# The opening of a fused attention and gated-FFN layer: order of the loads, and which engine normalises, squares and rotates

## The chip, the cores and the metric

One core of one Trainium2 chip. The metric is the device time of one execution in microseconds. Five engines run side by side: PE (TensorE, matmuls), ACT (ScalarE), DVE (VectorE), POOL (GpSimd) and SP (SyncE, which here only issues DMAs). DMAs are issued from SP's and from ACT's queue.

## The reference

```
xn  = layernorm(x)                                  # x: 1 x 2048 x 256, no learned scale
q,k,v = xn @ Wq + bq, xn @ Wk + bk, xn @ Wv + bv    # 16 query heads, 4 key/value groups, 16 wide
q,k = rope(q / (|q| + 1e-6) * alpha * 4), rope(k / (|k| + 1e-6))
y   = causal_softmax(q k^T / 4) v                   # a group serves 4 heads
gate, up = split(xn @ ternary(w_gate_up)^T)         # 2 x 1024
h   = silu(gate) * up
out = x + (y @ Wo + bo) + rms_norm(h) @ ternary(w_proj)^T
```

## The kernel before

The 2048 rows of x are 16 blocks of 128 rows; four blocks make a chunk of 512 rows. Three stages follow one another.

**Opening.** SP loads x chunk by chunk, then `bo`, `alpha`, the rope tables `cost` and `sint`, `wo`, and the first piece of the FFN weights (L341 to L356). ACT's queue issues the three biases and then `Wq`, `Wk`, `Wv` (L487 to L490). DVE takes the statistics of chunk 0 (L576 to L583) and writes its four normalised blocks (L797; the buffer `xn` lies in `probs`), then takes the statistics of the 12 other blocks together, prepares the scales of `alpha` and a guard against large ones (`guard`, L588 to L611), and then squares, sums, scales, rotates and splits chunk 0's q and k (`squares`, `rope_a`, `rope_b`, `rope_c`). The last of chunk 0's four blocks is rotated and split by POOL (`rope_block`). POOL first prepares constants and the bias rows (L391 to L414), and normalises the 12 blocks of chunks 1 to 3 (L421). For each pair of blocks PE transposes xn in fp32 (`x_turn`, L914), ACT copies the result out twice (fp32 `xT` L501, fp16 `xh` L502), PE multiplies each block with `wqkv` (L920) and adds the bias rows (L923), and ACT copies the 384 columns of q, k, v out (L506). `TURN_AHEAD` says which pairs are transposed ahead of which pair's projection: pairs 2 and 3 both go ahead of pair 2's. After the first four blocks PE runs 12 transposes whose results nobody reads (`keep_warm`, L932).

**The turn and the attention.** The split q and k of a chunk (`qs`, fp16) are transposed by PE in five units: 1 to 4 are the queries of one block each (8 transposes, L969), 0 is the keys of the chunk (16 transposes, L965). `UNITS` is their order. A unit takes one of three slots of PSUM in turn, so the fourth waits until the first has been copied out. DVE or ACT copies a unit to `stacks` (L304 for a unit of queries, L301 for the keys); ACT does the second and the fourth of chunks 0 and 1 (`BY_ACT`). Chunk 0's five units come after all 16 blocks have been projected, and the first scores after all five copies. Then come 160 steps, each for a chunk c of queries, a group i and a block of keys: PE makes scores (L1036), ACT exponentiates (L528), on the diagonal POOL masks (L457), PE multiplies with the values (L1053). In chunk 0 every step is on the diagonal. Chunk 1's squares are made by DVE between chunk 0's split and chunk 0's copies (`squares(1)`, L635 and L636), the rest of chunk 1's rope beside the first steps, its split (`rope_c(1)`) after the second group's last step. The order of PE's units, scores and values is written out by hand in `attention_plan`.

**FFN.** Gate, up, silu, squares and the down projection run over the four chunks in 32 tiles.

Semaphores that matter here: `xn_ready` (normalised blocks), `rstd_ready` (1 after chunk 0's statistics, 2 after the rest), `qkv_psum` and `qkv_ready` (a block projected, and copied out), `stack_ready` (split rows ready for the turn), `small_in` (the four small loads).

## Time and profile before

| what | us |
|---|---|
| median of 3 runs (lowest, highest) | 446.93 (446.34, 448.25) |
| the profiled execution's own time | 446.48 |
| its span in the trace | 444.6 |
| busy: PE, ACT, DVE, POOL | 395.0, 334.2, 279.9, 153.1 |
| first exponential of the attention starts at | 54.89 |
| SP's issue of the table `sint` lasts | 6.96 |

The median of the runs is 0.45 above the profiled execution. The profile's timeline lists groups of like instructions with start and length from the start of the span; in brackets stands how long the engine was idle before, and what released it. A length that covers several instructions includes the gaps between them. The granted clock of PE (PEclk) is 1.00 at 2.4 GHz and 0.50 at 1.2 GHz.

### The profile page before, as it was taken

Reading aid. Unit: us, or ns where it says so; the run is one execution under the profiler, and the core shown is the slowest. Engines: PE = TensorE matmul, PEld = TensorE weight load, DVE = VectorE, ACT = ScalarE, POOL = GpSimd, SP = SyncE. Lnnn points to the kernel's source line nnn. Section 1 sums busy time; section 2 is a strip of 40 time slices with the busy share of each in tenths; the row PEclk is TensorE's granted clock in tenths of the full one; section 3 lists DMA queues with packets and bytes.
Section 4 is the critical chain, followed back from the end, with each engine's and each line's share of the span. In section 5 each row is a group of like instructions: output and inputs, shape, how many; then the busy total and the mean of one; then the engine's idle time right before and its main releaser. Section 6 shows DMA issues by size and latency. Waiting matters only on the chain.

```text
span 444.6 us, 7614 instructions
## 1 busy us (share of the span) xinstructions
PE 395.0 (89%) x2916; PEld 156.4 (35%) x2916; DVE 279.9 (63%) x558; ACT 334.2 (75%) x456; POOL 153.1 (34%) x216
## 2 busy tenths in 40 slices
PE   4799588798889998899988989989899899999995
PEld 3465312332222241122221321211223366566664
DVE  3999685728925419993154589867223585766665
ACT  1165378678988969899969799999998655656561
POOL 4576076960322023402020060110201345555452
PEclk9699769799999999999999999999999999999999
DMA  6500001100100000110000011110000000101011
GB/s 212 114 1 0 2 3 59 38 2 1 47 19 9 26 1 0 49 54 19 25 4 24 25 49 50 46 63 10 25 0 1 26 0 1 48 1 49 1 47 49
DMA packets 15563, 13.37 MB, mean 30 GB/s; under 512 B 6048, under 2 KB 12960, under 8 KB 15520
## 3 DMA queue, kind: packets, MB, share of 16 engines
q1 hardware_dynamic: 14272, 12.20, 8.6%
q10 hardware_dynamic: 1248, 0.59, 0.5%
q8 instruction: 28, 0.46, 0.4%
q14 instruction: 15, 0.12, 0.1%
HBM read 6.50 MB, written 2.10 MB: 19 GB/s over the span
## 4 chain that ended last, share of the span: by engine, by line
PE 39%; ACT 32%; issue 14%; DVE 11%; POOL 2%; DMA 1%; POOLq 0%; DVEq 0%; ACTq 0%
ACT probs L528 31%; PE pp L1099 12%; PE pp L1053 10%; PE pp L1036 5%; PE pp L1115 5%; PE pp L1000 3%; POOL probs L457 1%; DMA x<-in_L_attn_x_dram 1%; DVE stats L576 1%; PE pp L965 1%; ACT stacks L301 1%; PE pp L1082 1%; PE pp L1072 1%; DVE probs L797 1%; PE pp L969 1%
## 5 line engine op out<-in xcount | busy, mean ns | idle before, releaser
L528 ACT ACTIVATE probs<-pp 128x1024 f32<-128x1024 f32 (+3 forms) x320 | 256.9, 968 | 30.4 <-PE pp L1036 30.0
L1053 PE MATMUL pp<-probs,vst 128*32 128x512 f32 (+3 forms) x1280 | 153.0, 550 | 3.2 <-POOL probs L457 2.1
L457 POOL TENSOR_SCALAR_AFFINE_SELECT probs<-probs 128x256 f32<-128x256 f32 x128 | 61.3, 492 | 222.9 <-ACT probs L528 221.1
L1036 PE MATMUL pp<-stacks 64*128 64x512 f16 (+3 forms) x640 | 107.3, 364 | 26.8 <-ACT probs L528 12.7
L1036 PEld LDWEIGHTS pp<-stacks 64*128 64x128 f16 x640 | 26.9, 94 | 163.3 <-ACT probs L528 135.7
L480 POOL TENSOR_TENSOR probs<-probs 128x512 f32<-128x512 f32 x28 | 42.7, 1525 | 35.7 <-ACT probs L549 35.6
L1099 PE MATMUL pp<-xh,qkv 128*128 128x512 f16 x128 | 48.5, 379 | 1.4 <-DVE probs L890 1.4
L1099 PE MATMUL pp<-xl,qkv 128*128 128x512 f16 x128 | 48.5, 379 | 0.0
L540 ACT ACTIVATE probs<-pp 128x512 f32<-128x512 f32 x32 | 19.1, 597 | 30.3 <-PE pp L1099 30.1
L1053 PEld LDWEIGHTS pp<-probs,vst 128*32 128x32 f32 x1280 | 25.7, 108 | 44.0 <-issue 28.6
L890 DVE TENSOR_TENSOR probs<-probs,pp 128x512 f32<-128x512 f32 x32 | 21.9, 685 | 20.3 <-ACT probs L540 17.4
L861 DVE COPY yraw<-pp 128x512 f32<-128x512 f32 x16 | 11.0, 690 | 34.1 <-PE pp L1053 34.1
L1115 PE MATMUL pp<-qkv,stacks 128*128 128x256 bf16 x256 | 32.5, 273 | 0.0
L734 DVE RECIPROCAL yden<-yden 128x512 f32<-128x512 f32 (+1 forms) x9 | 26.9, 2989 | 7.5 <-DMA yden<-yraw 7.5
L1115 PEld LDWEIGHTS pp<-qkv,stacks 128*128 128x128 f16 x256 | 25.1, 98 | 8.6
L920 PE MATMUL pp<-wqkv,xT 128*128 128x384 f32 x64 | 24.8, 520 | 0.2 <-ACT xT L501 0.2
L895 DVE TENSOR_TENSOR stacks<-probs,stacks 128x512 f16<-128x512 f32 x32 | 24.8, 775 | 0.1
L304 DVE COPY stacks<-pp 128x1024 f16<-128x1024 f16 x14 | 9.6, 690 | 23.7 <-PE pp L969 22.6
L546 ACT CAST stacks<-probs 128x512 f16<-128x512 f32 x32 | 19.6, 611 | 3.8 <-DVE probs L890 3.8
L833 DVE TENSOR_TENSOR x<-pp,x 128x1024 f32<-128x1024 f32 x3 | 3.7, 1224 | 26.5 <-PE pp L1000 26.5
L549 ACT ACTIVATE probs<-probs 128x512 f32<-128x512 f32 x32 | 20.2, 630 | 0.0
L506 ACT COPY qkv<-pp 128x384 f32<-128x384 f32 x16 | 7.4, 482 | 14.9 <-PE pp L923 14.9
(147 smaller groups left out, 392.4 us busy)
## 6 DMA issues: line engine op xcount, KB each, us to landing
x<-in_L_attn_x_dram SPq DMA_DIRECT2D x4, 512.0 KB, 9.6
w<-in_L_ffn_w_gate_up_dram SPq DMA_DIRECT2D x8, 256.0 KB, 2.7
ynum<-yraw SPq DMA_DIRECT2D x16, 128.0 KB, 2.7
yden<-yraw SPq DMA_DIRECT2D x16, 128.0 KB, 2.8
out_dram<-x SPq DMA_DIRECT2D x3, 512.0 KB, 3.0
w<-in_L_ffn_w_proj_dram SPq DMA_DIRECT2D x4, 256.0 KB, 3.3
out_dram<-x SPq DMA_DIRECT2D x4, 128.0 KB, 1.8
wqkv<-in_L_attn_Wq_dram ACTq DMA_DIRECT2D x1, 256.0 KB, 8.9
```

Source lines behind the costliest of these rows:

```text
L457: nc.gpsimd.affine_select(out=v, in_=v, compare_op=ALU.is_ge, fill=0.0, base=0, pattern=[[0, 2], [1, BLK]], channel_multiplier=-1).then_in ...
L480: nc.gpsimd.tensor_tensor(ssum[:, c % 2, :], ssum[:, c % 2, :], sq[:, n % 2, :], ALU.add).then_inc(ssum_ready, 1)
L528: nc.scalar.activation(probs_v[:, n % PRING, 2 * p:2 * p + 2, off:CH], pair(SLOT[("S", n, p)])[:, :, off:CH], ACT.Exp, scale=exp_scale).th ...
L549: nc.scalar.activation(sq[:, m % 2, :], hbuf[:, m % 3, :], ACT.Square).then_inc(sq_ready, 1)
L734: link(nc.vector.reciprocal(den, den))
L890: nc.vector.tensor_tensor(hbuf[:, n % 3, :], silu[:, n % 2, :], pp[:, 2 * (n % 2) + 1, :], ALU.mult).then_inc(h_ready, 1)
L895: nc.vector.tensor_tensor(hparts[:, m % HR, 1, :], hbuf[:, m % 3, :], hparts[:, m % HR, 0, :], ALU.subtract).then_inc(lo_ready, 1)
L920: mm(dst, xT[:, a, BLK * b:BLK * (b + 1)], wqkv[:, a, :], start=a == 0, stop=False)
L1036: ins = mm(pair(SLOT[u])[:, j, off:CH], kst[rows, i, BLK * s:BLK * (s + 1)], qst[rows, c % 2, RATIO // 2 * i + p, off:CH], start=True, sto ...
L1053: ins = mm(acc(i)[32 * r:32 * r + 32, off:CH], vst[:, s, i, :], probs_v[:, n % PRING, r, off:CH], start=s == 0, stop=n == LASTV[(c, i)])
L1099: ins = mm(pp[:, 2 * (n % 2) + half, :], wguT[:, a, F * half + 128 * ht:F * half + 128 * (ht + 1)], part[:, a, CH * c:CH * (c + 1)], start ...
L1115: ins = mm(pp[:, 4 + tb, 0:C], hparts[:, n % HR, k, BLK * tb:BLK * (tb + 1)], wpT[:, ht, :], start=ht == 0 and k == 0, stop=ht == NHT - 1 ...
```

## The change

The loads are put in another order. SP issues x chunk 0, then `Wq`, `Wk`, `Wv`, then x chunk 1, then the two tables, then x chunks 2 and 3, `bo`, `wo` and the first weight piece. ACT's queue issues `alpha` and the three biases only. Of the normalisation DVE keeps blocks 0 and 1, ACT takes blocks 2 to 7 (`ACT_NORMAL`), POOL keeps 8 to 15. ACT squares chunk 0's q and k straight from PSUM into `rb`, one instruction before each of the four copies; DVE sums all four in one instruction. DVE rotates and splits all four blocks of chunk 0; POOL's `rope_block` is gone. The first part of `guard` (it needs `alpha` alone) comes before the statistics of chunk 0, the second part after those of the rest. `squares(1)` moves from before chunk 0's copies to after them. `UNITS` now has the keys last, so that ACT copies units 2 and 4, and DVE 1, 3 and the keys.

```diff
-POOL_BLOCKS = [1, 0, 0, 0]
-UNITS = [1, 2, 3, 0, 4]
+ACT_NORMAL = (2, 3, 4, 5, 6, 7)
+UNITS = [1, 2, 3, 4, 0]
...
         def _(sp):
             for c in range(NCH):
                 sp.dma_start(x[:, BPC * c:BPC * (c + 1), :], x_v[:, BPC * c:BPC * (c + 1), :]).then_inc(x_in[c], 16)
-            for dst, src, w in ((bo[:, :], bo_d, C), (alpha[:, :], alpha_d, HEADS)):
-                sp.dma_start(dst, src[None, :].broadcast_to([128, w])).then_inc(small_in, 16)
-            sp.dma_start(cost[:, :, :], cos_v).then_inc(small_in, 16)
-            sp.dma_start(sint[:, :, :], sin_v).then_inc(small_in, 16)
+                if c == 0:
+                    sp.dma_start(wqkv[:, :, 0:C], wq_d.rearrange("(a p) n -> p a n", p=128)).then_inc(wqkv_in, 16)
+                    sp.dma_start(wqkv[:, :, C:QK], wk_d.rearrange("(a p) n -> p a n", p=128)).then_inc(wqkv_in, 16)
+                    sp.dma_start(wqkv[:, :, QK:QKV], wv_d.rearrange("(a p) n -> p a n", p=128)).then_inc(wqkv_in, 16)
+                if c == 1:
+                    sp.dma_start(cost[:, :, :], cos_v).then_inc(table_in, 16)
+                    sp.dma_start(sint[:, :, :], sin_v).then_inc(table_in, 16)
+            sp.dma_start(bo[:, :], bo_d[None, :].broadcast_to([128, C])).then_inc(bo_in, 16)
...
-            for c in range(1, NCH):
-
-                pool.wait_ge(rstd_ready, 2)
-                for b in range(BPC * c, BPC * (c + 1)):
+            pool.wait_ge(rstd_ready, 2)
+            for b in range(NBLK):
+                if b >= 2 and b not in ACT_NORMAL:
                     nc.gpsimd.tensor_scalar(xn[:, b, :], x[:, b, :], rstd[:, b:b + 1], nmr[:, b:b + 1],
-                                            ALU.mult, ALU.add).then_inc(xn_ready, 1)
+                                            ALU.mult, ALU.add).then_inc(xn_pool, 1)
...
             values(0)
-            rope_block(0)
...
+            act.dma_start(alpha[:, :], alpha_d[None, :].broadcast_to([128, HEADS])).then_inc(alpha_in, 16)
...
-            act.dma_start(wqkv[:, :, 0:C], wq_d.rearrange("(a p) n -> p a n", p=128)).then_inc(wqkv_in, 16)
...
+            def normal(b):
+                act.wait_ge(rstd_ready, 1 if b < BPC else 2)
+                nc.scalar.activation(xn[:, b, :], x[:, b, :], ACT.Identity, bias=nmr[:, b:b + 1],
+                                     scale=rstd[:, b:b + 1]).then_inc(xn_act, 1)
+
+            def square(b, src):
+                act.wait_ge(qkv_psum, b + 1)
+                nc.scalar.activation(rb[:, QK * b:QK * (b + 1)], src[:, 0:QK], ACT.Square).then_inc(squared, 1)
...
+            normal_pair()
             x_turned(0, pp[:, 0, :])
             for pb in range(PAIRS):
                 for p in TURN_AHEAD[pb]:
                     x_turned(p, pp[:, p % 2, :])
+                    if pb >= 2:
+                        normal_pair()
                 for b in (2 * pb, 2 * pb + 1):
-                    qkv_rows(b, pp[:, 2 + b % 4, 0:QKV])
+                    src = pp[:, 2 + b % 4, 0:QKV]
+                    if b < BPC:
+                        square(b, src)
+                    qkv_rows(b, src)
+                if pb < 2:
+                    normal_pair()
+                    if pb:
+                        normal_pair()
...
+            dve.wait_ge(alpha_in, 16)
+            guard_scales()
             statistics(0, BPC)
             dve.wait_ge(rstd_ready, 1)
-            for b in range(BPC):
+            for b in range(2):
                 nc.vector.tensor_scalar(xn[:, b, :], x[:, b, :], rstd[:, b:b + 1], nmr[:, b:b + 1],
                                         ALU.mult, ALU.add).then_inc(xn_dve, 1)
             statistics(BPC, NBLK)
-            dve.wait_ge(small_in, 16 * 4)
-            guard()
+            dve.wait_ge(rstd_ready, 2)
             dve.wait_ge(const_ready, 1)
+            guard_shift()
+            dve.wait_ge(big_ready, 1)
+            big = nc.vector.value_load(bigf[0:1, 0:1], min_val=0, max_val=1)
             squares(0)
             rope_a(0)
             rope_b(0)
             rope_c(0)
-            squares(1)
-            big = nc.vector.value_load(bigf[0:1, 0:1], min_val=0, max_val=1)
...
                 elif e[0] == "S":
                     if e[1] == 0:
+                        squares(1)
                         rope_a(1)
                         rope_b(1)
...
-                if 2 * pb < BPC:
-                    pe.wait_ge(xn_dve, 2 * pb + 2)
+                if pb == 0:
+                    pe.wait_ge(xn_dve, 2)
+                elif 2 * pb in ACT_NORMAL:
+                    pe.wait_ge(xn_act, 2 * pb)
                 else:
-                    pe.wait_ge(xn_ready, 2 * pb + 2 - BPC)
+                    pe.wait_ge(xn_pool, 2 * pb - len(ACT_NORMAL))
```

The order of instructions at the three places that matter. First ACT in the opening, from its first copy of a projected block to the transposes of pairs 2 and 3. Before (`qkv` takes the projected block, `xT` and `xh` the transposed pair; `pp` is PSUM):

```order
L506 COPY qkv<-pp 128x384 [waits qkv_psum] x4
L501 COPY xT<-pp 128x2x256 [waits xT_psum]
L502 CAST xh<-pp 128x2x256
L501 COPY xT<-pp 128x2x256 [waits xT_psum]
L502 CAST xh<-pp 128x2x256
```

The same stretch of ACT with the change (`probs<-x` is a normalised block, `rb<-pp` the squares):

```order
L491 ACTIVATE rb<-pp 128x320 [waits qkv_psum]
L482 COPY qkv<-pp 128x384 [waits qkv_psum]
L491 ACTIVATE rb<-pp 128x320 [waits qkv_psum]
L482 COPY qkv<-pp 128x384 [waits qkv_psum]
L486 ACTIVATE probs<-x,nmr,rstd 128x256 [waits rstd_ready] x2
L491 ACTIVATE rb<-pp 128x320 [waits qkv_psum]
L482 COPY qkv<-pp 128x384 [waits qkv_psum]
L491 ACTIVATE rb<-pp 128x320 [waits qkv_psum]
L482 COPY qkv<-pp 128x384 [waits qkv_psum]
L486 ACTIVATE probs<-x,nmr,rstd 128x256 [waits rstd_ready] x2
L477 COPY xT<-pp 128x2x256 [waits xT_psum]
```

Four copies stood ahead of `xT` of pair 2; now four squares, four copies and four normalised blocks do, and these blocks are the ones that pairs 2 and 3 are transposed from.

Second, DVE between the split of chunk 0 and its copies of the turned units, before:

```order
L665 COPY qs<-qs 128x3x16x16 [waits dve_step]
L668 COPY qs<-qs 128x4x4x16 [waits pool_split]
L669 COPY qs<-qs 128x4x4x48 [waits dve_step]
L670 COPY qs<-qs 128x16x16
L635 TENSOR_TENSOR rb<-qkv 128x1280 [waits qkv_ready]
L636 TENSOR_REDUCE n<-rb 128x80 [waits dve_step]
L808 TENSOR_LOAD bigf [waits dve_step]
L808 ISA x2
L304 COPY stacks<-pp 128x8x128 [waits turned] x3
```

With the change:

```order
L666 COPY qs<-qs 128x4x16x16 [waits dve_step]
L667 COPY qs<-qs 128x4x4x16
L668 COPY qs<-qs 128x4x4x48 [waits dve_step]
L303 COPY stacks<-pp 128x8x128 [waits turned] x2
L300 COPY stacks<-pp 128x4x4x128 [waits turned]
```

The squares of chunk 1 (L635, L636) and the load of `bigf` are no longer between them, and the last copy is that of the keys. Third, PE's turn of chunk 0, before:

```order
L969 MATMUL pp<-identh,qs 128x128 [waits stack_ready]
L969 MATMUL pp<-identh,qs 128x128 x7
L965 MATMUL pp<-identh,qs 128x128 [waits stack_ready,turned_out]
L965 MATMUL pp<-identh,qs 128x128 x15
L969 MATMUL pp<-identh,qs 128x128 [waits stack_ready,turned_out_act]
L969 MATMUL pp<-identh,qs 128x128 x7
```

With the change:

```order
L973 MATMUL pp<-identh,qs 128x128 [waits stack_ready]
L973 MATMUL pp<-identh,qs 128x128 x7
L973 MATMUL pp<-identh,qs 128x128 [waits stack_ready,turned_out]
L973 MATMUL pp<-identh,qs 128x128 x7
L969 MATMUL pp<-identh,qs 128x128 [waits stack_ready,turned_out_act]
L969 MATMUL pp<-identh,qs 128x128 x15
```

The fourth unit is a block of queries and waits for DVE's copy of the first; the keys come fifth and wait for ACT's copy of the second.

## Rows read from the trace of the kernel before

**Rows 1.** Timeline, 43 to 60 us: start, length, engine, line, operation

```profile
45.28 1.48 DVE L635 TENSOR_TENSOR rb<-qkv 128x1280 f32<-128x1280 f32 x1
45.49 0.48 ACT L506 COPY qkv<-pp 128x384 f32<-128x384 f32 x1 [0.98 <-PE pp L923]
...
46.07 1.50 PE L969 MATMUL pp<-identh,qs 128*128 128x128 f16 x24 [0.61 <-issue]
...
47.16 1.01 ACT L304 COPY stacks<-pp 128x1024 f16<-128x1024 f16 x1 [1.19 <-PE pp L969]
49.24 1.29 DVE L304 COPY stacks<-pp 128x1024 f16<-128x1024 f16 x2 [0.95 <-DVE n L636]
...
49.99 1.77 PE L965 MATMUL pp<-identh,qs 128*128 128x128 f16 x16 [2.42 <-DVE stacks L304]
...
51.80 1.86 ACT L301 COPY stacks<-pp 128x2048 f16<-128x2048 f16 x1 [3.63 <-PE pp L965]
...
53.30 0.20 DVE L641 TENSOR_SCALAR nvy<-n 128x80 f32<-128x80 f32 x1
...
54.24 1.35 PE L1036 MATMUL pp<-stacks 64*128 64x512 f16 x6 [1.62 <-ACT stacks L301]
...
54.89 4.33 ACT L528 ACTIVATE probs<-pp 128x1024 f32<-128x1024 f32 x6 [1.23 <-PE pp L1036]
```

**Rows 2.** Timeline, 0 to 25 us: the opening up to the first projected blocks

```profile
7.05 1.41 DVE L576 BATCH_NORM_STATS2 stats<-x 128x6 f32<-128x256 f32 x4 [7.05 <-DMA x<-in_L_attn_x_dram]
...
7.49 6.96 SPq L345 DMA_DIRECT2D sint<-in_sin_dram  x1
...
11.74 2.85 DVE L797 TENSOR_SCALAR probs<-x,rstd,nmr 128x256 f32<-128x256 f32 x4
...
13.74 2.09 PE L914 MATMUL pp<-identf,probs 128*128 128x128 f32 x8 [4.11 <-DVE probs L797]
...
21.96 0.17 DVE L583 SCALAR_TENSOR_TENSOR nmr<-mv,rstd 128x12 f32<-128x12 f32 x1
...
23.08 1.63 ACT L506 COPY qkv<-pp 128x384 f32<-128x384 f32 x4 [6.13 <-PE pp L923]
```

**Rows 3.** Timeline, 25 to 28 us: the second chunk's first pair of blocks

```profile
25.31 0.58 ACT L501 COPY xT<-pp 128x512 f32<-128x512 f32 x1 [0.61 <-PE pp L914]
...
25.95 1.56 PE L920 MATMUL pp<-wqkv,xT 128*128 128x384 f32 x4 [0.24 <-ACT xT L501]
```

**Rows 4.** DMA issues: KB, median us from issue to landing

```profile
wqkv<-in_L_attn_Wq_dram ACTq DMA_DIRECT2D x1, 256.0 KB, 8.9
bqkv<-in_L_attn_bq_dram ACTq DMA_DIRECT2D x1, 128.0 KB, 4.6
```

**Rows 5.** Line L341, loads of x: ns of an issue, starts, us to landing

```profile
L341 SPq DMA_DIRECT2D x<-in_L_attn_x_dram x4: 433/518/1497, 0.8 to 2.4; - x4
...
DMA to landing us min/median/max: 6.2/9.6/11.8
```

**Rows 6.** Groups of instructions: one ScalarE operation that reads SBUF

```profile
L549 ACT ACTIVATE probs<-probs 128x512 f32<-128x512 f32 x32 | 20.2, 630 | 0.0
```

**Rows 7.** Timeline, 80 us: PE turns chunk 1's keys

```profile
80.65 1.06 PE L965 MATMUL pp<-identh,qs 128*128 128x128 f16 x16
```

**Rows 8.** Line L301, the turn of the keys copied out by VectorE

```profile
L301 DVE COPY stacks<-pp x2: 1225/1225/1225, 136.6 to 224.0; 128x2048 f16<-128x2048 f16 x2
```

**Rows 9.** Timeline, 58 to 66 us: chunk 1 rope and a mask

```profile
58.31 1.58 POOL L457 TENSOR_SCALAR_AFFINE_SELECT probs<-probs 128x256 f32<-128x256 f32 x1 [0.30 <-ACT probs L528]
...
63.70 1.57 DVE L327 TENSOR_TENSOR ra<-ra,rb 128x1280 f32<-128x1280 f32 x1
```

**Rows 10.** Windows: length, each engine's busy us, PEclk, DMA share, GB/s

```profile
12.00:13.00 1.00, 0.00 (x0) 0.00 (x0) 1.00 (x2) 0.00 (x0) 0.92 (x2) 0.80 1.23 212
54.80:62.20 7.40, 6.30 (x36) 0.98 (x30) 6.94 (x17) 4.98 (x8) 5.14 (x8) 0.50 0.02 6
68.00:73.40 5.40, 4.62 (x50) 1.24 (x48) 3.44 (x5) 4.90 (x8) 3.46 (x7) 1.00 0.17 63
70.50:75.20 4.70, 4.17 (x46) 1.15 (x46) 4.51 (x9) 4.20 (x8) 4.11 (x8) 1.00 0.15 56
```

More of the change, by code:

```diff
@@ L429, in values @@
                     qkv_v[:, BPC * c:BPC * (c + 1), QK:QKV].rearrange("p n (g d) -> p n g d", g=GROUPS)).then_inc(v_ready, 1)
-            def rope_block(c):
-                b0 = BPC - POOL_BLOCKS[c]
-                n = POOL_BLOCKS[c]
-                def cast(dst, src):
-                    one = ones[:, None, None, :].broadcast_to([128, n, src.shape[2], D])
-                    return nc.gpsimd.tensor_tensor(dst, src, one, ALU.mult)
-                pool.wait_ge(scaled, c + 1)
-                rotate(nc.gpsimd, link, c, b0, BPC)
-                if c:
-                    pool.wait_ge(turned, NT * c)
-                split(nc.gpsimd, link, b0, BPC, cast)
-                nc.gpsimd.memset(warm[:, :], 0.0).then_inc(pool_split, 1)
             values(0)
-            rope_block(0)
             pool.wait_ge(xh_ready, PAIRS)
```

57 lines of the change are left out of this document (25 added, 32 removed).

## The prediction

> **What bounds the kernel now.** I read the timeline from the first exponential backwards. Each of the 160 attention steps follows the one before, and no event of the opening is tied to a fixed time, so whatever moves the first exponential (54.89) moves the end by as much, unless a later step takes it up. [rows 1] show what comes before it. ACT copies the last projected block out until 45.97, PE starts the turn at 46.07, and the first exponential is 8.8 later. Within those 8.8 the reader is to see two waits: DVE, whose own rope work ended before 45.28, makes chunk 1's squares until 48.29, loads a register, and copies its first unit only at 49.24, though PE had turned it by 46.6; so PE stands still from 47.57 to 49.99, because the fourth unit needs that slot. Then the keys take 1.77 on PE and 1.86 on ACT, and the first exponential comes 1.23 after that copy.
>
> Ahead of the turn two strands end almost together, PE's projections (45.97 with ACT's copy) and DVE's rope (45.28). [rows 2, 3] show PE's strand: first transpose at 13.74, when DVE has written two normalised blocks; first copy of a projected block on ACT at 23.08; `xT` of pair 2 at 25.31; projection of block 4 at 25.95. From there 12 blocks run to 45.97 with gaps under a microsecond, 20.0 in all. So the questions are when block 4 starts, what the turn costs, and whether DVE still fits.
>
> **The loads.** Chunk 0 was first in SP's queue before as well. It landed at 7.05 [rows 2], 6.2 after its issue, the least of the four [rows 4, 5]. New is that ACT's queue carries no `wqkv` beside it. Bounds for its landing: 7.05, nothing gained, and 5.4, which is where the first transfer of ACT's queue, 128 KB, landed (4.6 after its issue at 0.81). I take 6.7, near the first, since chunk 0 is four times as large and had no x ahead of it before either. `alpha`, now first on ACT's queue, should land by 5.4 and the seven small instructions of `guard_scales` need about 1.2 more (0.17 each, as L583 in [rows 2], with small gaps): 6.6, just under the statistics. They cost nothing while chunk 0 lands later than that, and up to 1.2 if it lands at 5.4. `wqkv` took 8.9 from ACT's queue and now stands right behind chunk 0: an issue at about 2 plus 8.9 is 10.9, before PE asks at 14.
>
> The DMA page of the Trainium skill (DMA: Bandwidth & Descriptors, Queues, rings and completion order) says that a DMA engine takes turns between the queues that have work. By that rule clearing ACT's queue would bring the landing towards 5.4; the trace cannot tell, as it has no load of x alone.
>
> Chunks 2 and 3 are now behind two tables. Before, the issue of `sint` held SP for 6.96, until 14.45 [rows 2]; the last chunk of x, 11.8 from an issue at 2.4, had landed at 14.2 [rows 5]. So an issue waits while too much lies ahead. With chunk 1 landing at about 10.5 the same wait ends there, and 6.2 more makes chunks 2 and 3 land at about 17. DVE's tail from the last chunk (four statistics 1.4, then about 3.4 to `rstd`) gives 21.8, against 22.13 before. The statistics of 12 blocks ran 7.5 from 14.59, and DVE is free for them at about 13.3 now, two blocks (1.4) sooner.
>
> **Up to block 4.** PE's first transpose moves with chunk 0: 13.74 - 0.35 = 13.4. The second pair comes from ACT, which has nothing else to do then. ACT's first projected block moves to 22.7.
>
> Here the change puts work on the path. Before, ACT had four copies in 1.63, 0.41 each (0.48 alone), and PE filled its wait with 12 idle transposes, because POOL normalised pairs 2 and 3 meanwhile. Now ACT has four squares, four copies and four normalisations before `xT` of pair 2. None of the new operations is in the trace. An ACT operation of 512 columns takes 0.63 from SBUF [rows 6] and 0.58 from PSUM [rows 3], one of 384 columns 0.48, so a column is about 0.8 ns: 0.36 apart for a square of 320 columns, 0.34 for a block of 256. Sum 4 x (0.36 + 0.41 + 0.34) = 4.4, from 22.7 to 27.2. The lower bound is that a normalisation costs only its columns, 0.2 each (3.9 in all); the upper, that they queue at full durations, 0.44 + 0.48 + 0.42 (5.4). I take 4.4. Block 4 starts 0.64 after `xT` as before [rows 3]: 27.8 instead of 25.95, **1.9 later**. The last copy then ends at 47.9. ACT reaches block 4's normalisation at 24.3, so `rstd` at 21.8 is covered by 2.5.
>
> **DVE's rope** comes to all four blocks. It sums the squares from 26.1 (1.5), then chunk 1's own rope is the measure: from 53.30 [rows 1] to 65.27 [rows 9], 12.0, and its split the 4.7 from 70.5 to 75.2, in which DVE was busy nearly throughout [rows 10]. 27.6 + 16.7 = 44.3, while PE works until 47.9. So 3.6 of cover: POOL's block on DVE and the waits for tables cost nothing, and the saved squares buy nothing either.
>
> **The turn.** At 47.95 PE starts units 1 to 3 (0.5 each). DVE copies unit 1 at once (0.65 each, 1.29 for two), ACT unit 2 from 1.1 to 2.1 after the start, as before. Unit 4 follows unit 3 without a wait; the keys start at 2.15, take 1.06 on PE at the full clock [rows 7] or 1.77 at half, and 1.23 on DVE [rows 8] instead of 1.86 on ACT. With 0.1 to the copy and 1.23 from it to the exponential that is 5.8, instead of 8.8: **3.0 off** (2.3 at half clock). First exponential 53.7, **1.2 sooner**.
>
> **Given back later.** `squares(1)`, 3.0 on DVE, now precedes `rope_a(1)`, which ends at about 67 instead of 65.3. The first group's values are copied out late by that much; the third group needs the buffer only 5 later, and `rope_c(1)` is due at 77. Chargeable is the meeting with POOL's masks: beside DVE's scaling one mask took 1.58 [rows 9]. 1.9 more of the first two groups lies beside such work; between 0 and 0.8, I take 0.2. The Trainium skill (SBUF — State Buffer, Who interferes with whom) says that a VectorE instruction with two SBUF inputs and a GpSimd one that reads SBUF exclude each other for a whole instruction. By that rule only the number of long two-input instructions after 54.9 counts; the squares are made before the first mask and the others were there before, so it would be 0.
>
> In chunks 2 and 3 the keys, 16 transposes instead of 8, now fall in the last steps, where masked steps already leave ACT short of scores: 0 to 0.5 for each, 0.2 together.
>
> **Sum** against the profiled execution's 446.48. The turn starts 1.9 later (chunk 0's 0.35 is in it) and is 3.0 shorter, which leaves -1.1; 0.4 comes back: -0.7, so 445.8. The median of the runs was 0.45 above that execution, so the forecast for the median is 446.93 - 0.7 = **446.2**.
>
> **Rivals.**
> - *The clock stays up.* PE's clock fell within 12 to 13, before PE had work at 13.74, and ran at half through the first group [rows 10]: 7.4 for that group against 5.4 for a full-clock one. If PE resumes before the fall, the stretch from 13.74 to 23.08 shrinks: four blocks at the 1.56 of [rows 3] are 6.2 of its 9.3, and with the transposes and biases beside them up to 2 goes; if it stays up through the turn, the first group does. For: PE's pause of 2.4 inside the turn [rows 1] goes. Against: one of 1.9 is left before the scores, and chunk 0 would have to land about a microsecond earlier. Saves 2: 444.2. Chance 0.22.
> - *Chunk 0 really comes alone*, at 5.4, because nothing large shares the DMA engines with it. Then 1.3 less, less up to 0.9 for `guard_scales`, and with PE back near 12.5 the clock may hold: 444.4. Chance 0.07. It is what the Trainium skill's rule on taking turns, above, would give.
> - *The change does not shorten the path*: ACT's block costs 5.4 and makes 447.2 of the forecast, and masks and keys at their upper ends, 1.8 instead of 0.4, 448.6; about 447.2. Chance 0.15.
> - *Slower: the loads queue.* If SP holds each later issue until the one before has landed, chunk 2 lands at 19.2 and chunk 3 at 22 to 25. `rstd` comes 4.8 later, at 27 to 30, while ACT stands at block 4's normalisation with its copies and `xT` behind it. It decides once chunk 3 lands after 19.5. 2.5 to 5.5 on the path: 448.7 to 451.7, about 450. For: one table alone held SP for 6.96. Against: the four loads of x were issued between 0.8 and 2.4, none waiting for another [rows 5]. Chance 0.06.
>
> **Chances.** The forecast has 0.50, with 445.2 to 447.3. A measurement of this kernel can tell about 0.5%, 2.2, from no change. Faster than 444.7: the clock 0.22, chunk 0 alone 0.04, the forecast's edge 0.02: 0.28. Slower than 449.2: 0.06. The rest, 0.66, is within. Range 442.8 to 449.0: it takes in the clock's gain with chunk 0's and ACT's dear case, and leaves out a double clock gain and the queued loads.
>
> **To look at.** Chunk 0 landing at 6.7; statistics of chunk 3 without a wait past 17; ACT's twelve operations in 4.4 and block 4 at 27.8; DVE's split done at about 44, idle to 48; the fourth unit without a wait; first exponential at 53.7; PEclk in the first group. A wait of ACT for DVE before block 4, DVE ending after PE, or an exponential at or after 54.9 would make it wrong.

## The result, and the profile after

The change made the kernel slightly slower: 447.76 us median (446.72 to 450.52, 20 runs) against 446.62 for the kernel before (444.92 to 448.81, 20 runs), ratio 1.0035 with a 95% interval of 1.0019 to 1.0050. The same two kernels again, later, gave 448.67 us and 1.0049 [1.0025, 1.0073], and 1.0002 [0.9978, 1.0026] for the kernel before against itself. So the loss is 0.35 to 0.5%, 1.6 to 2.2 us, and real, since both intervals lie above 1. It is about as small as the 0.5% that the forecast held to be the least a measurement can tell. The forecast had 0.7 us faster. The profiled execution took 448.78, its span is 446.9 (444.6 before).

Timeline of the changed kernel, opening. Columns as in [rows 1]; L486 is ACT's normalisation, L491 its square, L918 PE's transposes of x, L924 the projection:

```profile
6.63 1.41 DVE L578 BATCH_NORM_STATS2 stats<-x 128x6 f32<-128x256 f32 x4
...
9.39 1.17 POOL L404 TENSOR_SCALAR brow<-bqkv 96x384 bf16<-96x384 f32 x1 [3.46 <-DMA bqkv<-in_L_attn_bv_dram]
9.49 0.42 DVE L571 SCALAR_TENSOR_TENSOR rstd<-nvb,rstd 128x4 f32<-128x4 f32 x1
...
10.65 0.90 POOL L405 TENSOR_TENSOR bqkv<-bqkv,brow 32x384 f32<-32x384 f32 x1
10.73 0.84 DVE L570 SCALAR_TENSOR_TENSOR nvb<-nva,n 128x4 f32<-128x4 f32 x1
...
11.63 0.91 POOL L406 TENSOR_TENSOR bqkv<-bqkv,brow 32x384 f32<-32x384 f32 x1
11.80 0.76 DVE L585 SCALAR_TENSOR_TENSOR nmr<-mv,rstd 128x4 f32<-128x4 f32 x1
...
13.66 1.97 PE L918 MATMUL pp<-identf,probs 128*128 128x128 f32 x8 [3.73 <-DVE probs L798]
...
22.20 0.44 ACT L491 ACTIVATE rb<-pp 128x320 f32<-128x320 f32 x1 [5.33 <-PE pp L927]
...
23.57 1.12 ACT L486 ACTIVATE probs<-x,nmr,rstd 128x256 f32<-128x256 f32 x2
...
25.93 1.15 ACT L486 ACTIVATE probs<-x,nmr,rstd 128x256 f32<-128x256 f32 x2
26.93 0.63 ACT L477 COPY xT<-pp 128x512 f32<-128x512 f32 x1
27.23 0.63 PE L918 MATMUL pp<-identf,probs 128*128 128x128 f32 x4 [1.76 <-ACT probs L486]
...
27.69 2.51 PE L924 MATMUL pp<-wqkv,xT 128*128 128x384 f32 x4
```

There are three things to see. Chunk 0's statistics start 0.42 sooner than in [rows 2], but PE's first transpose only 0.08 sooner. ACT needs 4.73 from its first square to `xT`. And PE waits 1.76 for ACT's last two normalisations, after which four matmuls that took 1.56 in [rows 3] take 2.51. The windows of the same stretch say why; each row has its length, the busy time of PE, PE's weight loads, DVE, ACT and POOL, and then PEclk, DMA share and GB/s:

```profile
27.00:28.00 1.00, 0.78 (x5) 0.71 (x6) 0.86 (x5) 1.00 (x4) 0.00 (x1) 0.99 0.00 0
28.00:29.00 1.00, 1.00 (x3) 0.62 (x2) 0.90 (x4) 1.00 (x3) 0.00 (x0) 0.50 0.00 0
...
31.00:32.00 1.00, 1.00 (x4) 0.58 (x3) 0.93 (x3) 0.04 (x1) 0.00 (x0) 0.80 0.00 0
```

PE's clock falls to half just behind that wait, where PE is the bound. The projection's last copy ends at 49.32, 3.35 later than before.

The turn, in the same timeline:

```profile
48.84 0.48 ACT L482 COPY qkv<-pp 128x384 f32<-128x384 f32 x1 [0.98 <-PE pp L927]
...
49.42 2.02 PE L973 MATMUL pp<-identh,qs 128*128 128x128 f16 x32 [0.61 <-issue]
50.06 0.69 DVE L303 COPY stacks<-pp 128x1024 f16<-128x1024 f16 x1 [8.33 <-PE pp L973]
...
51.58 1.07 PE L969 MATMUL pp<-identh,qs 128*128 128x128 f16 x16
52.68 1.23 DVE L300 COPY stacks<-pp 128x2048 f16<-128x2048 f16 x1 [1.03 <-PE pp L969]
53.82 1.48 DVE L632 TENSOR_TENSOR rb<-qkv 128x1280 f32<-128x1280 f32 x1
54.38 0.77 PE L1040 MATMUL pp<-stacks 64*128 64x512 f16 x6 [1.73 <-DVE stacks L300]
54.81 1.94 ACT L530 ACTIVATE probs<-pp 128x1024 f32<-128x1024 f32 x2 [2.33 <-PE pp L1040]
```

From PE's first transpose to the first exponential are 5.4 us instead of 8.8, and PE stands still for no more than 0.14 between its units. DVE had been idle for 8.33 before its first copy. But the first exponential is at 54.81, only 0.08 sooner than in [rows 1], since 3.35 and 3.4 cancel. The second pair of traces says the same: 55.02 with the change, 54.86 before.

Behind it the change loses 2.4 us: from the first exponential to the end are 392.1 (444.6 - 54.89 = 389.7 before), and 392.2 against 390.1 in the second traces. By the copies of the finished groups, 0.62 is lost by the end of the fourth group, 0.18 more in chunk 1, 0.72 where chunk 2 begins and 0.86 where chunk 3 begins. The first two have no stop of their own. The two heads (the steps where a new chunk of queries begins) have one. PE at chunk 2's head, kernel before (L304 is the turn's last copy, of queries):

```profile
140.14 0.69 DVE L304 COPY stacks<-pp 128x1024 f16<-128x1024 f16 x1 [2.29 <-PE pp L969]
...
144.73 0.63 PE L1053 MATMUL pp<-probs,vst 128*32 128x256 f32 x6 [0.95 <-issue]
```

The same head in the changed kernel (L300 is the turn's last copy, now of the keys):

```profile
141.04 1.23 DVE L300 COPY stacks<-pp 128x2048 f16<-128x2048 f16 x1 [3.46 <-PE pp L969]
...
143.85 0.62 PE L1057 MATMUL pp<-probs,vst 128*32 128x256 f32 x2
...
146.16 0.63 PE L1057 MATMUL pp<-probs,vst 128*32 128x256 f32 x6 [1.69 <-issue]
```

PE stops in the middle of a unit of eight matmuls, for 0.95 before and 1.69 now, and the profile names no releaser ("issue"). Counted from the end of the turn's last copy (140.83 before, 142.27 now) it goes on 3.90 and 3.89 later. At chunk 3's head the stops are 1.80 and 2.68; there PE stops between the last chunk's values and the new chunk's first scores. In the changed kernel:

```profile
230.62 0.85 PE L1057 MATMUL pp<-probs,vst 128*32 128x384 f32 x8
...
234.16 0.60 PE L1040 MATMUL pp<-stacks 64*128 64x512 f16 x4 [2.68 <-issue]
```

### The profile page after: what moved, and what is told of

It reads as the page before. It is cut to its first block, busy times and chain, and to the rows that moved or that the text cites. A ratio compares the mean times of both kernels' runs of the same rounds, so it can differ in the third digit from the quotient of the medians.

```text
span 446.9 us, 7607 instructions
## 1 busy us (share of the span) xinstructions
PE 394.3 (88%) x2916; PEld 155.8 (35%) x2916; DVE 279.1 (62%) x546; ACT 336.9 (75%) x466; POOL 144.1 (32%) x204
## 4 chain that ended last, share of the span: by engine, by line
PE 48%; ACT 29%; issue 14%; DVE 4%; POOL 3%; DMA 1%; POOLq 0%; DVEq 0%; ACTq 0%
ACT probs L530 28%; PE pp L1057 12%; PE pp L1103 11%; PE pp L1040 6%; PE pp L924 5%; PE pp L1119 5%; PE pp L1004 3%; POOL probs L434 2%; DMA x<-in_L_attn_x_dram 1%; PE pp L973 1%; PE pp L918 1%; PE pp L969 1%; PE pp L1086 1%; PE pp L1076 1%; DVE stacks L300 1%
## 5 line engine op out<-in xcount | busy, mean ns | idle before, releaser
L434 POOL TENSOR_SCALAR_AFFINE_SELECT probs<-probs 128x256 f32<-128x256 f32 x128 | 62.5, 503 | 240.5 <-ACT probs L530 238.6
L1040 PE MATMUL pp<-stacks 64*128 64x512 f16 (+3 forms) x640 | 105.9, 359 | 28.2 <-ACT probs L530 13.6
L303 DVE COPY stacks<-pp 128x1024 f16<-128x1024 f16 x12 | 8.3, 691 | 31.1 <-PE pp L973 31.0
L924 PE MATMUL pp<-wqkv,xT 128*128 128x384 f32 x64 | 25.6, 534 | 0.0
L1103 PEld LDWEIGHTS pp<-xh,qkv 128*128 128x128 bf16 x128 | 12.8, 100 | 14.0 <-DVE probs L892 1.9
```

The costliest lines, as they stand in the source:

```text
L434: nc.gpsimd.affine_select(out=v, in_=v, compare_op=ALU.is_ge, fill=0.0, base=0, pattern=[[0, 2], [1, BLK]], channel_multiplier=-1).then_in ...
L924: mm(dst, xT[:, a, BLK * b:BLK * (b + 1)], wqkv[:, a, :], start=a == 0, stop=False)
L1040: ins = mm(pair(SLOT[u])[:, j, off:CH], kst[rows, i, BLK * s:BLK * (s + 1)], qst[rows, c % 2, RATIO // 2 * i + p, off:CH], start=True, sto ...
L1103: ins = mm(pp[:, 2 * (n % 2) + half, :], wguT[:, a, F * half + 128 * ht:F * half + 128 * (ht + 1)], part[:, a, CH * c:CH * (c + 1)], start ...
```

## Experiments

Ratios are to the kernel before, timed beside each version on the same chip. Versions of different chips are best compared by their ratios.

**Controls.** The kernel before again and the change again, quoted for their spread; their times stand above.

> The kernel before, unchanged, as a control. My theory and every other: ratio 1.000. Its second trace says how far one execution stands for the others: the first exponential within 0.5 us of 54.89, the gap of PE at the head of chunk 3 near the 1.80 of the first trace if that gap belongs to the kernel, and anywhere between 1.8 and 2.7 if it is chance.

First exponential at 54.86, stops of 1.29 and 1.94 at the two heads.

> The changed kernel, unchanged, as a control beside its variants: 1.0035 of the kernel before, as in the 20 runs. Its second trace says whether block 4's late start (27.7) and PE's clock at half from 28 to 31.5 belong to the kernel; if they do, block 4 starts at 27.5 to 29 again and the last projected block is out at 48.3 to 49.5.

Block 4 at 27.91, last copy 49.54, first exponential 55.02, stops of 1.65 and 2.71. So the wait, the fall of the clock and the longer stops are in both traces of the change.

**1. The change with one part put back at a time.**

Keys fourth again in chunks 2 and 3:

```diff
+def units(c):
+    return UNITS if c < 2 else [1, 2, 3, 0, 4]
```

(`units(c)` takes the place of `UNITS` in the plan and in DVE's waits.)

> The changed kernel with the old order of the turn (keys fourth, a block of queries fifth) for chunks 2 and 3 only. My theory: with the keys fifth, DVE copies the last unit out 1.4 us later (142.27 instead of 140.83 in the traces), PE takes the branch at the head of the next chunk that much later, and the matmuls behind it come late: 0.8 us at each of chunks 2 and 3. Then this kernel is 1.5 us faster than the change (about 446.2), the first exponential stays at 54.8, and the values of the eighth group are copied out less than 0.8 us later than in the kernel before instead of 1.43. Rival: the 1.5 us are the clock's chance or the late rope of chunk 1, and this kernel is as slow as the change (447.7).

447.53 us, 1.0021 [0.9999, 1.0044]. PE's stops at the heads: 1.21 and 2.12 instead of 1.69 and 2.68. The expected 1.5 us are not shown in time: the interval takes in the change's own 1.0035.

POOL normalises blocks 4 to 15, ACT only 2 and 3:

```diff
-ACT_NORMAL = (2, 3, 4, 5, 6, 7)
+ACT_NORMAL = (2, 3)
```

> The changed kernel, but POOL normalises blocks 4 to 15 and ACT only 2 and 3. My theory: ACT's four normalisations ahead of the second chunk delay block 4's projection by 1.7 us and PE's wait lets its clock fall, 1.5 more: with them gone block 4 starts at about 25.7 instead of 27.7, at the full clock, the last projected block is out by 46.3 instead of 49.3, and the kernel is 3.0 us faster than the change (about 444.7). Rival: PE then waits for POOL, whose blocks 4 and 5 come as late (both start after rstd at 22.1), or ACT's squares alone hold it: less than 1 us is gained.

446.42 us, 1.0007 [0.9989, 1.0026]: block 4 at 25.34, last copy 45.26, first exponential 50.76 in its profile. The profiled execution (443.94) is the quickest of the 12; the median gains 1.3 us on the change and not the 3.0 expected.

Chunk 1's squares right behind `rope_c(0)`, as before the change:

```diff
             rope_c(0)
+            squares(1)
...
-                        squares(1)
                         rope_a(1)
```

> The changed kernel, but chunk 1's squares are made directly behind chunk 0's split again, where DVE is idle from 41.7 to 50.1 in the changed kernel. My theory: free there; chunk 1's rope then ends 3 us sooner, the first group's values are copied out at about 67 instead of 70.1, the masks meet less of it, and 0.5 to 0.7 us of the time between the first exponential and the end of the fourth group comes back: about 447.1. Rival (from my prediction): the meeting costs 0.2 or nothing, and this kernel equals the change within 0.3 us.

447.23 us, 1.0032 [1.0010, 1.0054], no gain that shows: the rival. The copy of the fourth group starts 26.07 behind the first exponential, against 26.06 in the change and 25.44 in the kernel before. The turn is 5.4 us with the squares early too, as it is with them late: DVE is far enough ahead either way.

POOL's bias rows behind the first `rstd`:

```diff
             pool.wait_ge(bias_in, 16 * 3)
+            pool.wait_ge(rstd_ready, 1)
```

> The changed kernel, but POOL starts the bias rows only when chunk 0's rstd is ready. My theory: the bias rows, 1 us sooner than before, now run beside DVE's small instructions and stretch two of them to 0.84 and 0.76 us; without them PE's first transpose comes at about 12.4 instead of 13.66. The bias rows then end at about 18.5, before PE asks at 21.5. Gain 1.0 to 1.3 us in the first exponential (53.6), 446.6 in the time. Rival: the two instructions are stretched by something else (the DMA traffic, ACT), nothing changes, or the bias rows become the wait of the four bias matmuls.

447.87 us, 1.0034 [1.0015, 1.0053]. Its profile has the first `rstd` done at 11.07 (12.56 in the change) and the first transpose at 12.09 (13.66): the bias rows did hold DVE's chain. All of it comes through in that profile: block 4 at 26.02 (27.69), last copy 47.45 (49.32), first exponential 52.94 (54.81), though the clock fell at 25 to 29 here too. The timed runs have none of it. The profiled execution (446.53) was the quickest of the 12, and no profile shows what the others did.

**2. The turn's part alone, on the kernel before.** First with chunk 1's squares later and keys fifth in chunks 0 and 1 only, then with keys fifth in all chunks, then with the squares alone, keys as before. The edit of the squares is the same in all three:

```diff
             rope_c(0)
-            squares(1)
             big = nc.vector.value_load(bigf[0:1, 0:1], min_val=0, max_val=1)
...
                     if e[1] == 0:
+                        squares(1)
                         rope_a(1)
```

> The kernel before with the turn's part of the change alone: squares of chunk 1 behind the copies of chunk 0's units, keys fifth in chunks 0 and 1, keys fourth in chunks 2 and 3. The opening is that of before. My theory: the turn shrinks by 2.5 to 3.4 us, nothing is given back at the chunks' heads, 0.6 is given back in chunk 0's groups: first exponential at about 52.2, 2 to 2.5 us faster than before (444 to 444.5). Rival: the later steps take up what the turn gives, and it equals before.

444.27 us, 0.9945 [0.9922, 0.9967].

> The kernel before with the turn's part of the change as the change has it: chunk 1's squares later and keys fifth of five in all four chunks. The only difference from the version whose chunks 2 and 3 keep keys fourth is the keys' place in those two. Theory (keys last cost where PE comes to a new chunk's scores: 0.7 us at chunk 2's head and 0.9 at chunk 3's in the traces): 0.8 to 1.6 us slower than that version, ratio 0.9963 to 0.998. Rival (those two gaps come from elsewhere, or are made up behind): ratio 0.9935 to 0.9955.

445.70 us, 0.9975 [0.9954, 0.9995]: by the ratios 1.3 us above the one with keys fifth only in chunks 0 and 1, though the intervals just overlap, and stops of 2.12 and 2.35 against 1.20 and 1.97.

> The kernel before with one edit: chunk 1's squares and sums are issued behind the turn's copies (where the change has them); keys stay fourth of five in every chunk. Theory (the turn was long because two DVE instructions of 1.5 us each stood ahead of its copies; the place of the keys matters little): turn from the first transpose to the first exponential 5.8 to 6.3 us instead of 8.8 to 9.2, first group's copy later as in the version with the turn alone (15.3 us behind the first exponential against 10.4), ratio to before 0.994 to 0.997, within 0.002 of the turn-alone version's 0.9945. Rival (the keys' place is what shortens the turn): turn over 7.5 us, ratio 0.999 to 1.002.

443.38 us, 0.9932 [0.9913, 0.9950] in 6 runs, and once more, in 12:

> The same kernel as the version with chunk 1's squares alone moved, again: ratio 0.991 to 0.996 if the first figure holds; 0.997 or more would say that it was a lucky set of six runs.

444.34 us, 0.9947 [0.9929, 0.9966]. So the squares' place alone gives as much as the turn's part; the keys' place adds nothing that shows in chunks 0 and 1. The turn of this kernel in its first profile (last copy of the projection, PE's units, the keys, first exponential):

```profile
44.49 0.48 ACT L506 COPY qkv<-pp 128x384 f32<-128x384 f32 x1 [0.98 <-PE pp L923]
...
45.07 1.50 PE L969 MATMUL pp<-identh,qs 128*128 128x128 f16 x24 [0.62 <-ACT qkv L506]
45.71 0.69 DVE L304 COPY stacks<-pp 128x1024 f16<-128x1024 f16 x1 [0.47 <-PE pp L969]
...
46.46 1.07 PE L965 MATMUL pp<-identh,qs 128*128 128x128 f16 x16
...
48.65 1.49 DVE L635 TENSOR_TENSOR rb<-qkv 128x1280 f32<-128x1280 f32 x1
...
50.44 4.33 ACT L528 ACTIVATE probs<-pp 128x1024 f32<-128x1024 f32 x6 [1.01 <-PE pp L1036]
```

DVE copies at 45.71, as PE delivers, where in [rows 1] it was still squaring; 5.4 us again, with the keys fourth.

**3. The opening alone**: the change with squares early and keys fourth in every chunk.

```diff
-UNITS = [1, 2, 3, 4, 0]
+UNITS = [1, 2, 3, 0, 4]
...
             rope_c(0)
+            squares(1)
```

> The change with the turn put back: chunk 1's squares right behind chunk 0's rope, keys fourth of five in every chunk; what stays is the loads, ACT's normalisations and squares, and all of the rope on DVE. Theory (the opening costs 3.3 us up to the turn, but DVE is then so far ahead that its squares for chunk 1 do not hold the turn's copies long): last copy of the projection near 49.3, turn 5.8 to 7 us, first exponential 55.2 to 56.3 against 54.9 in before, nothing given back in chunks 2 and 3, ratio 1.001 to 1.004. Rival (opening and turn are independent terms that add): turn 8.8 us, first exponential at 58, ratio 1.006 to 1.009. Second rival (the opening's delay is an accident of single profiles): ratio 0.998 to 1.000.

445.95 us, 0.9994 [0.9972, 1.0017]. Its timeline:

```profile
27.41 0.63 PE L918 MATMUL pp<-identf,probs 128*128 128x128 f32 x4 [1.77 <-ACT probs L486]
27.87 1.48 PE L924 MATMUL pp<-wqkv,xT 128*128 128x384 f32 x4
...
47.34 0.48 ACT L482 COPY qkv<-pp 128x384 f32<-128x384 f32 x1 [0.98 <-PE pp L927]
47.91 1.50 PE L973 MATMUL pp<-identh,qs 128*128 128x128 f16 x24 [0.61 <-issue]
48.63 1.52 DVE L303 COPY stacks<-pp 128x1024 f16<-128x1024 f16 x2 [3.69 <-PE pp L973]
...
50.48 1.87 ACT L300 COPY stacks<-pp 128x2048 f16<-128x2048 f16 x1 [0.46 <-PE pp L969]
...
53.36 4.33 ACT L530 ACTIVATE probs<-pp 128x1024 f32<-128x1024 f32 x6 [1.01 <-PE pp L1040]
```

and the window behind PE's wait:

```profile
28.00:29.00 1.00, 1.00 (x5) 0.56 (x4) 0.88 (x4) 1.00 (x3) 0.00 (x0) 1.00 0.00 0
```

The wait is the same 1.77, but the clock stayed up, and the last copy ends at 47.82, as the forecast for the change had it (47.9). The turn is 5.45 us although the squares are early: with the whole rope done at 42.01, DVE had finished the squares and stood idle for 3.69. The first rival, a turn of 8.8 us, fell. The expectation itself missed (last copy near 49.3, ratio 1.001 to 1.004). The second rival, that the opening's delay is an accident of single profiles, named the ratio that came (0.998 to 1.000), and it is half right: the 1.9 us up to block 4 are there in this profile, the loss by the clock is not.

The fourth corner, opening of the change, keys fourth everywhere, squares late:

> The change with keys fourth of five in every chunk, chunk 1's squares later as in the change. Closes the table: nothing changed 1.000, squares later alone 0.9932, opening alone (squares early) 0.9994. Theory (opening and squares' place take away the same wait, so together they give no more than the opening alone): turn 5.4 to 5.5 us, first exponential 53.3 to 53.9 with the clock up at block 4 (54.8 where it falls there), ratio 0.998 to 1.002. Rival (the gains add): ratio 0.992 to 0.994. Second rival (squares later, behind a late first exponential, cost time of their own, whatever the keys do): ratio 1.002 to 1.005, as the change.

448.13 us, 1.0024 [1.0003, 1.0044], within the second rival's 1.002 to 1.005: none of the gain of the squares' move is left. It is slower than the kernel before; slower than the version with squares early it may be, but those intervals overlap. In its profile the clock fell at 27 to 31 (last copy 48.82, first exponential 54.30), and the copy of the fourth group starts 26.01 behind the first exponential against 25.26 in the version with squares early.

The table, keys fourth in all four:

| | squares early | squares late |
|---|---|---|
| opening before | 1 | 0.9932 and 0.9947 |
| opening of the change | 0.9994 [0.9972, 1.0017] | 1.0024 [1.0003, 1.0044] |

**4. What of the opening costs.** The last kernel with `ACT_NORMAL = (2, 3)`:

> The change with keys fourth of five in every chunk and two ACT normalisations instead of six (POOL does blocks 4 to 15). Theory (the four extra ACT normalisations cost 1.2 to 2.4 us ahead of block 4 and nothing else holds): block 4 at 25.3 to 25.9, last copy 45.3 to 46, turn 5.4, ratio 0.993 to 0.997, 0.002 to 0.005 below the version with six. Rival (the time won there is lost again behind the turn, where DVE then runs chunk 1's squares and rope late): ratio within 0.0015 of the version with six.

445.17 us, 0.9956 [0.9936, 0.9976], 3.0 us below the version with six. Its PE rows:

```profile
24.80 0.63 PE L918 MATMUL pp<-identf,probs 128*128 128x128 f32 x4 [0.65 <-POOL probs L415]
...
25.90 0.63 PE L918 MATMUL pp<-identf,probs 128*128 128x128 f32 x4 [0.47 <-POOL probs L415]
...
26.36 0.81 PE L924 MATMUL pp<-wqkv,xT 128*128 128x384 f32 x2
```

The wait of 1.76 has become one of 0.47, and the clock is at 1.00 from 28 to 32. It is so in all three profiles of versions with two ACT normalisations and the bias rows in place. Of the nine profiled executions with six, the clock fell behind the long wait in six (the change twice, and four variants) and not in three. The cost of a fall is 1.4 to 1.7: from block 4 to the last copy are 21.3 to 21.6 where it fell (21.63 in the change) and 19.94 where it did not (so in the opening alone). In none of the seven profiles with the old opening is there such a wait, or such a fall.

Two versions with several parts put back, three (keys in chunks 2 and 3, two normalisations, squares early) and these with the bias rows late:

> The changed kernel with three parts undone: POOL normalises blocks 4 to 15, chunk 1's squares directly behind chunk 0's split, keys fourth in chunks 2 and 3. My theory: the three losses add up: first exponential at about 50.8 as in the trace with POOL's normalisation, then the 0.5 to 1 us of the chunks' heads, so 442.5 to 444, faster than both kernels. Rival: the medians of the single undoings (1.2, 0.1 and 0.6 us) say that the traces overstate it: 445.5, no faster than before.

> The change with four parts put back or moved: keys fourth in chunks 2 and 3, two ACT normalisations instead of six, chunk 1's squares early, and POOL's bias rows behind the first rstd. Against the version with the first three alone it differs only by the bias rows. Theory (the bias rows beside DVE's rstd chain take the 0.4 us that the earlier load gave, and more; with ACT's block short, an earlier first transpose reaches block 4, which then waits for rstd of chunks 1 to 3): first transpose near 12.1, first rstd at 11.1, block 4 at 25.0 to 25.6 against 26.6, ratio 0.993 to 0.996. Rival (block 4 is held by the rstd of the later chunks and ACT's four squares, so nothing comes through): ratio 0.996 to 0.998, as in the version with three.

445.05 us, 0.9961 [0.9941, 0.9981], and 445.55 us, 0.9966 [0.9946, 0.9987]. The first missed its 442.5 to 444 and came near its rival's 445.5, though it is faster than the kernel before, which the rival denied. The second came within its rival's 0.996 to 0.998: the late bias rows gave nothing in time even here. Block 4 came at 26.62 and 25.15. In the second, PE's first transpose was at 12.03, and PE then waited 1.75 for POOL's first two blocks behind the second `rstd` (22.15); the clock fell behind that wait, at 25 to 28, and the last copy ended at 46.76 against 46.54.

**5. The stops at the heads of chunks 2 and 3.** In all 17 profiles of kernels that have the branch PE went on between 3.5 and 4.6 us after the turn's last copy, at both heads. That copy is what PE waits for before the branch around the exact row maxima, a long body that isn't entered. The two stops together last 4.2 on average (3.7 to 4.5) in the six profiles with keys fifth in chunks 2 and 3, and 3.3 (2.6 to 3.9) in the eleven with keys fourth, so the keys' place is worth 0.9 over all of them, where the first pair of traces had 1.6. These versions have no branch in chunks 2 and 3, on PE and DVE (left out is the guard's part for these chunks):

```diff
-                    with nc.tensor.If(big > 0):
-                        ...
+                    if c < 2:
+                        with nc.tensor.If(big > 0):
+                            ...
```

> The change without the branch around the exact row maxima in chunks 2 and 3, on PE and DVE (the branch is not entered with these inputs; its part of the program is left out, the waits before it stay). Theory (PE stops because it jumps over the branch's long body, and it can jump only when the turn's last copy is out, so keys fifth make that later): the stops of 1.7 us at chunk 2's head and 2.7 at chunk 3's are gone or under 0.5, ratio 0.992 to 0.997. Rival (the stop is something else, DVE's division beside it for one): stops as before, ratio 1.002 to 1.006.

443.88 us, 0.9945 [0.9923, 0.9966]. PE at chunk 2's head, with keys fifth:

```profile
142.26 0.61 PE L1042 MATMUL pp<-stacks 64*128 64x512 f16 x4
142.80 0.64 PE L1059 MATMUL pp<-probs,vst 128*32 128x256 f32 x8
143.37 0.86 PE L1042 MATMUL pp<-stacks 64*128 64x512 f16 x4
```

The unit of eight runs through; no idle time of PE by "issue" is left at either head. From first exponential to end: 387.9 instead of 392.1, though DVE's division (3.34 us) still stands in the same place, so the division is not the cause.

> The same with keys fourth of five in every chunk. Theory: without the branch the keys' place in chunks 2 and 3 is worth nothing, so this is within 0.002 of the version with keys fifth and no branch (0.992 to 0.997). Rival (the keys' place costs by the length of its copy or by PE's sixteen transposes among the last steps): 0.0025 or more below it.

444.19 us, 0.9947 [0.9927, 0.9968]: without the branch the keys' place is worth nothing that shows.

> The kernel before with chunk 1's squares later, without the branch in chunks 2 and 3. Theory: its stops at the two heads, 0.8 to 1.3 and 1.8, go: 2.5 to 3 us off 0.9932 to 0.9947, ratio 0.987 to 0.990. Rival (the steps around the heads are bound by ACT, which then takes up most of it): 0.991 to 0.994.

441.04 us, 0.9875 [0.9853, 0.9897], the quickest of all. It gives up the guard in two chunks; of the versions that keep it, the one with the squares alone moved is the quickest.

The changed kernel's DMA view from 141 to 148 us shows what moves there, queue by queue (packets, MB, share) and GB/s in 40 slices of 0.175 us:

```profile
GB/s 0 0 0 0 0 0 0 47 0 0 0 0 0 0 94 0 0 0 0 0 0 0 0 0 0 0 0 0 0 0 0 0 0 47 0 0 0 0 0 0
...
q8 instruction: 1, 0.02, 1.0%
q14 instruction: 2, 0.02, 0.6%
```

Nothing but the instruction queues moved data: at 142.2, when the last copy ends, at 143.5, and at 146.8. At chunk 3's head, 229 to 236 us:

```profile
GB/s 0 0 0 0 0 0 0 0 0 0 0 0 0 0 94 0 0 0 0 0 0 0 0 0 0 0 0 0 0 0 0 0 94 47 0 0 0 0 0 0
q8 instruction: 2, 0.03, 2.4%
```

The packet at 231.5 (16 KB, queue q8) starts as PE stops, and PE goes on 2.7 later. It is so at all 34 heads of the 17 profiles with the branch: a packet of 16 KB on q8 starts 1.1 to 2.0 after the turn's last copy, and PE goes on 2.3 to 2.8 after the packet starts. Without the branch (the change with keys fifth) q8 moves nothing at those places: its packets stand at 139.2 and 155.8, and at 225.6 and 242.6. So the stop goes with the branch and its body, which were left out together and on PE and DVE at once; and it goes with a transfer on an instruction queue. That PE waits for this very packet is what the spacing suggests; it isn't shown, as no version holds back the transfer alone.

## Why the prediction was wrong

The forecast was -0.7 us; the two traces have +2.3, and the ratios of the timed runs come to +1.6 and +2.2. The time lies inside the range given, the direction doesn't. Two steps failed. The last copy of a projected block came 1.5 later than forecast, since PE's clock fell behind the new wait, and what is given back behind the first exponential was put at 0.4 and came to 2.4, most of it in the stops at the heads. The turn gave 0.4 more than forecast, so 1.5 + 2.0 - 0.4 makes up the 3.0 between -0.7 and +2.3. By its own steps:

- **The loads** were right in size: chunk 0 landed at 6.61 (6.7), `alpha` by 5.31 (5.4), chunks 2 and 3 at 15.67 and 17.04 (17), second `rstd` 22.08 (21.8). Neither rival on loads came. By the rule of the Trainium skill (DMA: Bandwidth & Descriptors, Queues, rings and completion order) that a DMA engine takes turns between the queues with work, chunk 0 was to land towards 5.4 with ACT's queue cleared. It landed at 6.61, 5.8 after its issue against 6.2 before. That is a gain, and a small one; ACT's queue still carried 200 KB of `alpha` and biases.
- **First transpose, 13.4: missed, 13.66.** POOL's bias rows now start at 9.39 instead of 10.40, beside DVE's chain for `rstd`, and two instructions of 0.16 became 0.84 and 0.76. Each ends with the POOL instruction beside it (11.57 and 11.55; 12.56 and 12.54). Bias rows later gave a first `rstd` at 11.07. In the kernel before the same rows met the normalised blocks instead: the first two took from 11.74 to 13.68, and 1.00 in the change. So the meeting moved from the blocks to the chain, and what the earlier load gave went with it. The Trainium skill (SBUF — State Buffer, Who interferes with whom) says that a VectorE instruction with two SBUF inputs contends with a GpSimd one that reads SBUF. The trace agrees for these two instructions; beside the first bias row (L404, 9.39 to 10.56) only one of DVE's was stretched, to 0.42, and the four after it took 0.16 each. The prediction used that rule for the squares and not for this place.
- **Up to block 4, 1.9 later: 27.69 for 27.8, by errors that cancel, which is luck.** ACT started at 22.20 instead of 22.7 and took 4.73 instead of 4.4 for its twelve instructions: a square took 0.33 up to the next instruction, a copy 0.36 and a normalisation 0.50 (taken as 0.36, 0.41 and 0.34). From `xT` to block 4 were 0.76 instead of 0.64, as PE turned pair 3 first.
- **Last copy, 47.9: missed, 49.32.** The step assumed that from block 4 on PE needs 20.0, as before; it took 21.6. The added wait of PE, 1.76 instead of none, was counted in time and not in clock, and a fall of the clock cost 1.4 to 1.7 more in six of nine profiles. The prediction had the clock only as a gain, as the rival "the clock stays up" (0.22). In the first profile of the change it did stay up from 11 to 27, in the second it was at half from 11 to 18; their first exponentials, 54.81 and 55.02, are 0.2 apart.
- **DVE, done at 44.3 with 3.6 of cover: mis-sized, 41.74 and 7.7.** The rope took 10.9 instead of 12.0 and the split 3.5 instead of 4.7. With so much cover the squares' move is redundant, which the prediction didn't see, though its own numbers say it: the squares left in place would have ended at 44.3 + 3.0 = 47.3, before the turn. This error doesn't change the sum, as the turn is counted once. The opening alone gives the same 5.4 us turn (experiment 3); it costs 1.9 (3.4 with the clock's fall) to buy what the move of one line gives for less.
- **The turn, 3.0 off: 3.4.** That DVE's squares held it is right for the kernel before: their move alone gives 0.9932 and 0.9947 there. The keys' place, which the prediction counted in too, wasn't needed.
- **Given back, 0.4: the term that was mis-sized most, 2.4.** Keys fifth were given 0.2 for chunks 2 and 3 together, with an upper end of 0.5 each; the two heads lost 0.72 and 0.86 in the first pair of traces, and 0.9 together over 17 profiles. The reason given (more transposes among masked steps) was wrong: the keys delay the branch behind the turn's last copy, and without the branch their place is worth nothing that shows. Of the squares' price, taken as 0.2, nothing firm is shown. Up to the fourth group the change lost 0.62 against one trace of the kernel before and 0.28 against the other; squares early against late gave 0.75 in one pair of profiles (experiment 3) and nothing in another (26.07 and 26.06, experiment 1). So zero, by the rule of the Trainium skill above, isn't refuted either.
- **The rival on the slower side**, loads that queue, didn't occur: DVE waited 0.78 for chunk 2. The rival that the change doesn't shorten the path had about 447.2, near what came, by other terms: ACT's block at 5.4 (measured 4.73), masks and keys at 1.8. No rival had the two mechanisms that decided, clock lost behind a new wait, and a branch made later.

What stays open: what the 0.62 is made of, masks, clock or chance; when the clock falls behind a wait of 1.76 and when not, in one and the same opening; and why the late bias rows, which bring the first exponential forward by 1.9 in one profile, never showed in timed runs.

## What to carry to other kernels

Ask of each part of a change whether another part already removes its wait: here two edits each cured the same 3.4 us, one at little cost and one for 1.9 us and a clock risk, and together they gave no more than the second alone. Work moved onto an engine that another waits for can be charged twice, for its length and for what the waiting engine's clock does afterwards. And before an item is put last in a list, look at what is released by the end of the list; here it was a branch whose cost began to run only then.

## What was unexpected in the hardware

- A branch around a long body that isn't entered cost PE 1.7 and 2.7 us in the change and 0.95 and 1.80 before, with no releaser named; without it in two chunks the change went from 1.0035 and 1.0049 to 0.9945. In 34 of 34 stops a packet of 16 KB on an instruction queue started 2.3 to 2.8 before PE went on. At chunk 3's head PE stops at the branch itself. At chunk 2's the six matmuls that follow the branch in the program still run first, so the profile's "issue" stands beside an instruction in the middle of a unit that has nothing to do with it.
- A DVE instruction of 4 columns went from 0.16 to 0.84 beside one POOL instruction of 384 columns.
- PE's clock fell behind a wait of about 1.75 for pair 2's or pair 3's blocks in seven of the ten profiles that have one, and at that place in none of the ten that have not. So with the same wait the clock was kept in one execution and lost in another.
- An ACT normalisation of 256 columns from SBUF, with a scale and a bias for each row, took 0.50 up to the next instruction, more than the 0.36 of a copy of 384 columns from PSUM. Such instructions lasted 0.62 to 0.66, no less than the 0.63 of one with 512 columns in [rows 6].
